# Two heads in one stack, and score products that read half of the array's rows

### What is the reference?

```python
# outer attention
xh = x.reshape(bs, seq_len, H, d)
t = jnp.einsum('bshd,hde->bshe', xh, Wqk)
scores = jnp.einsum('bshe,bthe->bhst', t, xh) / jnp.sqrt(jnp.asarray(d, x.dtype))
attn = jax.nn.softmax(scores, axis=-1)
...
# attention of the two layers
att = jnp.einsum('bhqd,bhkd->bhqk', q, k) * hd ** (-0.5)
att = jnp.where(causal, att, -jnp.inf)
att = jax.nn.softmax(att, axis=-1)
y = jnp.einsum('bhqk,bhkd->bhqd', att, v).transpose(0, 2, 1, 3).reshape(Bb, T, C)
```

### Which lines change?

The queries of two heads lie in one stack as the keys do, and the rows for the negated maximum follow each head's own 48 rows (48 and 49, 112 and 113). Each product of the first pass reads 48 rows at row 0 or row 64, and each of the second pass 50 rows there. The second pass takes the heads of a step in the order 1 0 3 2, and the exponential writes to the place of that head. The setup clears no query stack any more.

```diff
-    SHIFT_ROW = 64 + KROWS
+    SROWS = KROWS + 2
...
-        stacks = sb("stacks", [P, 6, PAIRS, S], BF16)
-        Qs = [[stacks[:, 2 * n + a] for a in range(2)] for n in range(2)]
-        Ks = [stacks[:, 4 + n] for n in range(2)]
+        stacks = sb("stacks", [P, 4, PAIRS, S], BF16)
+        Qs = [stacks[:, n] for n in range(2)]
+        Ks = [stacks[:, 2 + n] for n in range(2)]
...
+        def second_head(n):
+
+            return n ^ 1
...
-                    sp.dma_start(dst[a][64 * a:64 * a + KROWS, :, :],
+                    sp.dma_start(dst[64 * a:64 * a + KROWS, :, :],
...
-                    sp.dma_start(Qs[q][n % 2][SHIFT_ROW:SHIFT_ROW + 2, 2 * g + n // 2, :], shift[g % 2][n::HG, :]).then_inc(rows_shifted(ph, g), 16)
+                    at = 64 * (n % 2) + KROWS
+                    sp.dma_start(Qs[q][at:at + 2, 2 * g + n // 2, :], shift[g % 2][n::HG, :]).then_inc(rows_shifted(ph, g), 16)
...
-            link(pool.memset(stacks[:, 2:4], 0.0))
...
-                    act.activation(probs(ph, step)[:, n, :], bank_k(ph, u)[:, 0:w], ACT.Exp, scale=SCALE).then_inc(s["exp_done"], 1)
+                    act.activation(probs(ph, step)[:, second_head(n), :], bank_k(ph, u)[:, 0:w], ACT.Exp, scale=SCALE).then_inc(s["exp_done"], 1)
...
-            link(dve.memset(stacks[:, 0:2], 0.0))
...
-                    pe.matmul(bank_q(ph, v)[:, 0:w], Qs[q][h % 2][0:SHIFT_ROW, h // 2, c * P:(c + 1) * P],
-                              Ks[q][0:SHIFT_ROW, h // 2, 0:w], start=True, stop=True).then_inc(s["scores_q"], 1)
+                    pe.matmul(bank_q(ph, v)[:, 0:w], Qs[q][at:at + KROWS, h // 2, c * P:(c + 1) * P],
+                              Ks[q][at:at + KROWS, h // 2, 0:w], start=True, stop=True).then_inc(s["scores_q"], 1)
...
-                    u, h = step * HG + n, g * HG + n
+                    u, h = step * HG + n, g * HG + second_head(n)
...
-                    pe.matmul(bank_k(ph, u)[:, 0:S - lo], Ks[q][:, h // 2, c * P:(c + 1) * P],
-                              Qs[q][h % 2][:, h // 2, lo:S], start=True, stop=True).then_inc(s["scores_k"], 1)
+                    pe.matmul(bank_k(ph, u)[:, 0:S - lo], Ks[q][at:at + SROWS, h // 2, c * P:(c + 1) * P],
+                              Qs[q][at:at + SROWS, h // 2, lo:S], start=True, stop=True).then_inc(s["scores_k"], 1)
```

More of the change, by code:

```diff
@@ L222, in adaln_block @@
         LATE_LOADS = 16 * (1 + 2 * L + 6)
-        DVE_SILU = 2 * len(Vt) + 2 + 3
+        DVE_SILU = 2 * len(Vt) + 1 + 3
         DVE_CONDT = DVE_SILU + 4
@@ L415, in stack_k @@
             def stack_k(ph, b, q):
-                stack(ph, b, [Ks[q]] * 2, k_dram, ph.s["k_spilled"], ph.s["k_stacked"])
+                stack(ph, b, Ks[q], k_dram, ph.s["k_spilled"], ph.s["k_stacked"])
             def shift_rows(ph, b, q, g):
@@ L1433, in first @@
                     w = first_width(ph, c)
+                    at = 64 * (h % 2)
                     if v == 0:
```

### What does the profiler show before the change?

How to read it: one execution, slowest core, us unless ns; L and a number is a source line. 1 busy time by engine, 2 the same in 40 slices (tenths; PEclk the granted TensorE clock), 3 DMA queues, 4 the chain that set the end, 5 groups by cost and what they waited for, 6 DMA issues and landing times.

```text
span 1947.4 us, 39726 instructions
## 1 busy us (share of the span) xinstructions
PE 1786.4 (92%) x11407; PEld 947.6 (49%) x11407; DVE 1200.1 (62%) x4108; ACT 1039.2 (53%) x2143; POOL 562.3 (29%) x654
## 2 busy tenths in 40 slices
PE   4899999999879999997999999999989999996798
PEld 2233333333334444443677777777734444443476
DVE  4888888888378888884222222222288898883334
ACT  1366666666636666765333433334346666664332
POOL 5112232213144445532100000000335455522022
PEclk9899999999979999999999999999989999997799
DMA  3821223331133333330000000000333333320232
GB/s 90 197 51 35 63 52 66 66 66 33 35 66 67 68 66 66 67 67 2 1 1 1 0 0 0 0 0 0 65 67 67 67 66 78 72 51 1 77 104 58
DMA packets 74538, 97.40 MB, mean 50 GB/s; under 512 B 11296, under 2 KB 65023, under 8 KB 69759
## 3 DMA queue, kind: packets, MB, share of 16 engines
q1 hardware_dynamic: 73726, 93.39, 21.6%
q0 software_dynamic: 640, 2.10, 0.4%
HBM read 54.79 MB, written 39.85 MB: 49 GB/s over the span
## 4 chain that ended last, share of the span: by engine, by line
PE 79%; DVE 6%; issue 5%; DMA 4%; SPq 3%; ACT 2%; POOL 1%; DVEq 0%; ACTq 0%; POOLq 0%
PE bank L1557 14%; PE bank L1564 14%; PE bank L1449 14%; PE bank L1464 14%; PE bank L1438 11%; PE bank L1405 4%; PE bank L1354 2%; DVE row_max L1054 2%; DMA stacks<-shift 1%; SPq L392 1%; PE bank L1425 1%; ACT work L788 1%; PE bank L1383 1%; DMA k_parts_dram<-k_parts 1%; PE bank L1369 1%
## 5 line engine op out<-in xcount | busy, mean ns | idle before, releaser
L788 ACT ACTIVATE work<-bank 128x512 f32<-128x512 f32 (+3 forms) x1536 | 675.0, 492 | 406.7 <-PE bank L1449 391.8
L1438 PE MATMUL bank<-stacks 112*128 112x512 bf16 (+3 forms) x1536 | 496.5, 336 | 42.9 <-DVE row_max L1051 15.0
L1051 DVE CUSTOM_DVE_ANT_0 bank<-bank,mask_q 128x512 f32<-128x512 f32 (+3 forms) x1024 | 479.7, 510 | 86.8 <-PE bank L1438 73.8
L1449 PE MATMUL bank<-stacks 128*128 128x512 bf16 (+3 forms) x1536 | 491.7, 334 | 36.9 <-ACT work L788 21.0
L1054 DVE TENSOR_REDUCE row_max<-bank 128x1 f32<-128x512 f32 x512 | 326.5, 681 | 76.1 <-PE bank L1438 73.1
L1449 PEld LDWEIGHTS bank<-stacks 128*128 128x128 bf16 x1536 | 152.5, 102 | 401.5 <-ACT work L788 305.5
L1464 PE MATMUL bank<-work,Vt 128*32 128x512 f32 (+3 forms) x3072 | 329.2, 500 | 7.1 <-ACT av_sb L794 3.0
L903 ACT ACTIVATE work<-bank,cols 128x512 f32<-128x512 f32 x256 | 176.0, 687 | 286.6 <-PE bank L1557 282.8
L1564 PEld LDWEIGHTS bank<-w_sb,work 128*128 128x128 f32 x2560 | 296.1, 192 | 26.5 <-issue 25.4
L1564 PE MATMUL bank<-w_sb,work 128*128 128x128 f32 x2560 | 299.3, 275 | 0.0
L1224 DVE SCALAR_TENSOR_TENSOR yr<-bank,combine,yr 128x128 f32 (+1 forms) x256 | 72.1, 344 | 343.9 <-PE bank L1564 343.9
(11 more groups left out here) (186 smaller groups left out, 1386.7 us busy)
## 6 DMA issues: line engine op xcount, KB each, us to landing
stacks<-q_parts_dram SPq DMA_DIRECT2D x48, 384.0 KB, 6.0
stacks<-k_parts_dram SPq DMA_DIRECT2D x48, 384.0 KB, 5.5
q_parts_dram<-q_parts SPq DMA_DIRECT2D x48, 192.0 KB, 2.8
w_sb<-in_L_ffn_e_w_dram SPq DMA_DIRECT2D x32, 256.0 KB, 3.0
q_parts_dram<-q_parts SPq DMA_DIRECT2D x48, 128.0 KB, 2.8
stacks<-shift SPq DMA_DIRECT2D x384, 2.0 KB
k_parts_dram<-k_parts SPq DMA_DIRECT2D x32, 192.0 KB, 5.2
k_parts_dram<-k_parts SPq DMA_DIRECT2D x32, 128.0 KB, 4.7
```

Source lines behind the costliest of these rows:

```text
L788: act.activation(probs(ph, step)[:, n, :], bank_k(ph, u)[:, 0:w], ACT.Exp, scale=SCALE).then_inc(s["exp_done"], 1)
L1051: dve.tensor_tensor_reduce(bank_q(ph, v)[:, 0:w], bank_q(ph, v)[:, 0:w], mask_q[:, S - w:S], 1.0, NEG, ALU.add, ALU.max, row_max[:, at:at ...
L1438: pe.matmul(bank_q(ph, v)[:, 0:w], Qs[q][h % 2][0:SHIFT_ROW, h // 2, c * P:(c + 1) * P], Ks[q][0:SHIFT_ROW, h // 2, 0:w], start=True, stop ...
L1449: pe.matmul(bank_k(ph, u)[:, 0:S - lo], Ks[q][:, h // 2, c * P:(c + 1) * P], Qs[q][h % 2][:, h // 2, lo:S], start=True, stop=True).then_in ...
```

### How long did it take before?

| what | value |
|---|---|
| time, median of 3 runs | 1951.0 us (1947.7 to 1956.54) |
| span of the profiled execution | 1947.4 us |
| PE busy | 1786.4 us, 92% |
| DVE busy | 1200.1 us, 62% |
| ACT busy | 1039.2 us, 53% |
| POOL busy | 562.3 us, 29% |
| chain that ended last | PE 79%, DVE 6%, issue 5%, DMA 4% |
| first pass products, L1438 | 1536, 496.5 us busy |
| second pass products, L1449 | 1536, 491.7 us busy |
| exponentials, L788 | 1536, 675.0 us busy |
| row maxima, L1051 and L1054 | 1024 and 512, 479.7 and 326.5 us busy |

### What happened to the run time?

New time over old: 1.047, so slower.

The changed kernel took 2041.6 us (median of 4 runs, 2036.7 to 2053.2) against 1953.6 us before (with a fourth run added to the three of the table): 1.047 times as long (95% interval 1.043 to 1.051). It is slower by 88 us; the profiled execution has a span of 2051.5 us against 1947.4 us.

The account below looks back on a forecast made before the run. The prediction took the attention stages to be bound by TensorE, VectorE and ScalarE handing banks round a ring. Savings of 30 us outer, 35 us causal and 1 us setup, 66 us off 1951, gave 1885 us, 8 in 10 within 1830 to 1945.

Parts of the forecast that it names:

- Products on different halves run side by side: Attention score products: two row blocks expected to run side by side, cutting TensorE's step from 2.75 to 1.87 us.
- The outer attention gains 30 us: Outer attention stage: 0.25 us of each 3.6 us step saved on the path, 7% of 430 us or 30 us.
- The causal stages gain 35 us between them: Two causal attention stages: narrower products and half the outer share save about 4.5% of 780 us, or 35 us.
- The way to a slower end: Attention steps: halves not side by side, each change exposing latency, 4.1 us against 3.6, about 2040 us; slower given 0.09.
- The clearing of the setup: Setup: dropping the clearing of the query stacks was expected to save about 1 us.

### Why was the prediction wrong?

The forecast was 1885 us, faster by 66 us, and the kernel took 2041.6 us for 1953.6 us, slower by 88 us. Step by step:

**Products on different halves run side by side.** Right. In the changed kernel a product of the second pass and one of the first start 0.01 us apart, and the next pair 0.22 us later.

**The outer attention gains 30 us.** Right, in mechanism and size. From its first row maximum to its last it took 420.0 us for 450.8, and VectorE's busy share rose from 84% to 89%, at a granted clock of 1.00 from 200 to 400 us. The forecast took 0.25 us off each step of four heads; 30.8 us over the stage's 128 steps are 0.24 us.

**The causal stages gain 35 us between them.** This is the step that failed. They took 400.2 and 416.9 us for 349.9 and 347.3, 120 us more. The forecast counted each product at the same 2.4 GHz after the change as before it, and never asked what else a product of half the rows does. (Its sum has a slip too: half of 7% is 3.5%, or 27 us, and not 4.5% or 35 us. Beside 120 us that is nothing.) In the causal stages the mean granted clock fell to about three quarters; within nearly every sequence it goes from 1.00 to 0.50 for some 25 us and comes back. While it is at 0.50, TensorE's other work (weightings, projections, transposes) is slow as well (a weighting product of 512 columns takes 1058 ns for 603), and VectorE and ScalarE wait. Of the 157 us between forecast and measured time this step makes up nearly all.

**The main cause of the outcome** is this clock, and what lets it fall is that the score products read 48 or 50 rows in place of 112 or 128. It is shown by a pair of runs that compute the same thing, both with all heads scored from the even heads and no two score products side by side: with 112 and 128 rows read, the kernel took 1955.9 us, and TensorE's clock was 1.00 from 200 to 400 us; with 48 and 50 rows it took 2558.4 us, with the clock at 0.52 in the same stretch and TensorE busy 99% of it. The weightings, untouched in both, took 1060 ns for 604. (The two differ in the order of the second pass too, but the old order in the changed kernel left the mean clock where it was, 0.854 for 0.858.) The zeros that the old query stacks held in the other head's rows looked like wasted work, and they held the clock up. That the low clock is cause and not companion is shown by issuing each first pass product of the causal stages twice and throwing one away: the clock rose from 0.86 to 0.92 over the run, and the kernel went from 2041.6 to 1986.7 us, faster with 1024 products more.

Half of the rows alone does not settle the clock. The changed kernel's outer stage reads 48 and 50 rows as well and kept 1.00 with its products side by side. With every product on the lower half the clock was at 0.50 for most of the outer stage and then, with the same products, at 1.00 from 664 us to the stage's end. And more products of half the rows brought it up. So half-row products leave room for the low clock, and how much of such work TensorE gets through counts beside the rows. What exactly the clock goes by, and why the changed kernel's outer stage kept it where its causal ones did not, stays open.

**The way to a slower end** that the forecast named, halves that do not run side by side, gave 2040 us, near the measured time, but it is not what happened. The halves do run side by side, and that helps: with the order of the second pass put back, which leaves fewer neighbours on different halves, the kernel took 2076.2 us. That the forecast's 2040 us lies near the measured time is chance.

**The clearing of the setup** was put at 1 us. The first row maximum starts 4.1 us earlier (50.3 for 54.4 us). The transfers' sizes stayed as they were, as forecast.

The rest of the 104 us between the two profiled executions: 7.2 and 8.2 us in the two stretches between attention stages and 3.7 us at the end. The clock of the changed kernel is low at the edges of these too (0.78 from 900 to 1,000 us, with the end of the first causal stage in it), but no run takes them apart.

The Trainium skill, "TensorE: Matmul & The Clock Gate", section "Part 1: The HAM clock gate", has the clock set by how busy TensorE has been lately, and warns of idle gaps. By that rule alone the run with all products on the lower half, busy 99% of the time from 200 to 600 us, would have had its full clock; it was at 0.50 for most of that, so here the measurement decides. The two levels of that section, 1.2 and 2.4 GHz, are those of the traces, 0.50 and 1.00.

### What carries over to other kernels?

Before narrowing a product to fewer of TensorE's rows, ask what holds the clock: rows that multiply zeros cost no time of their own (at clock 1.00 a product of 512 columns took 381 ns with 112 rows and 383 ns with 48), and taking them away can let the clock fall to half for everything on the engine. Read the granted clock stage by stage, not as one mean: here one stage kept 1.00 and gained 31 us, and two fell to about 0.75 and lost 120 us, so the same edit can be right for one stage and wrong for the next. And when neighbouring products change between row shapes, look whether the weight load still starts ahead of its product.

### What did the runs show of the hardware?

- TensorE at 99% busy with products of 48 and 50 rows stood at 0.50 of its clock from 200 to 600 us, but for short returns; with 112 and 128 rows, over half of them against zeros, it had 1.00 in the outer stage from 80 us on. In the changed kernel the fall at 844 us came after 5.0 of 6 us in work, with no pause over 0.43 us.
- The same half-row products, none side by side, ran at 0.50 for most of 600 us and then at 1.00 for over 100 us, with TensorE busy 97%: either clock can last over the same work. With the two halves side by side the clock came up at 80 us and stayed at 1.00 to about 480 us.
- Adding 1024 products of 48 rows that are thrown away made a kernel 55 us faster (2041.6 to 1986.7 us) and raised its mean clock from 0.858 to 0.924.
- Alternating 48-row and 128-row products put their starts 0.32 us apart at full clock, for 0.22 us where all read 112 or 128 rows.
- The recorded clock can lag: in the run with all products on the lower half it shows 1.00 up to 200 us, while the weightings took 1060 ns from 80 us on, as they do at 0.50.
